# WKV exponentials from one difference per step, and chunk 0 ahead of chunk 1 through the attention

**Trace summary.** One profiled execution on the slowest core, in us unless ns is written; L12 is line 12 of the kernel. 1 busy time (PEld: TensorE's weight loads), 2 busy tenths in 40 slices (PEclk: granted clock), 3 DMA queues, 4 the chain that ended last, 5 costly groups with the idle time before them and its releaser, 6 DMA issues.

```text
span 145.8 us, 1968 instructions
## 1 busy us (share of the span) xinstructions
PE 128.5 (88%) x673; PEld 101.4 (70%) x673; DVE 122.8 (84%) x226; ACT 84.0 (58%) x164; POOL 23.7 (16%) x47
## 2 busy tenths in 40 slices
PE   6999899997898999999999999999998037398992
PEld 6787677784677777777777776777776037296771
DVE  0747979999999998789999959985568997999972
ACT  0736534977258668840875158866688585925400
POOL 3000000000000000000000000100059996862000
PEclk9999999999999999999999999999999955559999
DMA  4999994000000000000000000000000000000004
GB/s 144 309 404 419 424 415 178 0 0 2 0 0 2 0 0 4 0 0 0 0 0 0 4 0 0 0 2 4 0 0 0 0 0 0 0 4 0 0 0 162
DMA packets 4040, 9.03 MB, mean 62 GB/s; under 512 B 576, under 2 KB 2624, under 8 KB 3776
## 3 DMA queue, kind: packets, MB, share of 16 engines
q1 hardware_dynamic: 3024, 8.03, 14.2%
q10 hardware_dynamic: 1008, 0.90, 2.0%
HBM read 8.34 MB, written 0.59 MB: 61 GB/s over the span
## 4 chain that ended last, share of the span: by engine, by line
PE 54%; DVE 32%; issue 5%; ACT 5%; POOL 2%; DVEq 0%; POOLq 0%; ACTq 0%
PE ps L1099 16%; PE ps L1284 11%; PE ps L1366 5%; PE ps L1361 4%; PE ps L1362 4%; PE ps L1125 4%; DVE mx L1037 3%; PE ps L1207 3%; DVE mx L1049 3%; DVE arena L1053 2%; DVE bmax L652 2%; DVE arena L1029 2%; DVE mx L1013 1%; PE ps L1218 1%; DVE arena L772 1%
## 5 line engine op out<-in xcount | busy, mean ns | idle before, releaser
L1207 PE MATMUL ps<-mean_w 128*128 128x128 f32 x94 | 15.9, 336 | 5.9 <-POOL arena L356 2.5
L1207 PEld LDWEIGHTS ps<-mean_w 128*128 128x128 f32 x94 | 15.1, 247 | 6.7 <-POOL arena L356 2.9
L1099 PE MATMUL ps<-xk,wkey 128*128 128x288 f32 x64 | 16.1, 407 | 0.0
L1284 PE MATMUL ps<-front,wval 128*128 128x288 f32 x64 | 16.0, 406 | 0.0
L1099 PEld LDWEIGHTS ps<-xk,wkey 128*128 128x128 f32 x64 | 12.1, 190 | 3.6 <-issue 0.4
L1284 PEld LDWEIGHTS ps<-front,wval 128*128 128x128 f32 x64 | 12.2, 190 | 3.4
L606 ACT ACTIVATE arena<-ps,wrow 128x288 f32<-128x288 f32 x24 | 11.5, 497 | 4.9 <-PE ps L1366 4.9
L1361 PE MATMUL ps<-x_hi,ffn_hi 128*128 128x288 f16 x48 | 12.7, 286 | 0.0
L1362 PE MATMUL ps<-x_hi,ffn_lo 128*128 128x288 f16 x48 | 12.7, 286 | 0.0
L504 ACT ACTIVATE front<-ps 128x288 f32<-128x288 f32 x16 | 6.6, 409 | 8.8 <-PE ps L1099 8.6
L1366 PE MATMUL ps<-x_lo,ffn_hi 128*128 128x288 f16 x48 | 9.8, 286 | 0.0
(11 more groups left out here) (180 smaller groups left out, 315.4 us busy)
## 6 DMA issues: line engine op xcount, KB each, us to landing
wkey<-wkey_dram SPq DMA_DIRECT2D x1, 1024.0 KB, 10.2
wval<-wval_dram SPq DMA_DIRECT2D x1, 1024.0 KB, 12.2
front<-patches_dram ACTq DMA_DIRECT2D x6, 144.0 KB, 4.7
front<-patches_dram SPq DMA_DIRECT2D x1, 864.0 KB, 6.0
front<-wtok_dram SPq DMA_DIRECT2D x6, 128.0 KB, 4.1
ffn_raw<-wgate_dram SPq DMA_DIRECT2D x1, 768.0 KB, 7.9
ffn_raw<-wup_dram SPq DMA_DIRECT2D x1, 768.0 KB, 13.6
ffn_raw<-wdown_dram SPq DMA_DIRECT2D x1, 768.0 KB, 15.0
```

Source lines behind the costliest of these rows:

```text
L1099: last = pe.matmul(dst, w[:, k, m * P:(m + 1) * P], src[:, c, k, :], start=(k == 0), stop=(k == blocks - 1))
L1207: pe.matmul(ps[:, b, 0:P], mean_w[:, :], mean_w[:, :], start=True, stop=True)
L1284: last = pe.matmul(bank(VALB[c] + m), wval[:, k, m * P:(m + 1) * P], hidden[:, k, c * CT:(c + 1) * CT], start=(k == 0), stop=(k == HK - 1))
```

**Old kernel.**

- time, median of 3 runs: 148.53 us (147.9 to 148.68)
- profiled execution: its own time: 147.96 us
- profiled execution: span: 145.8 us
- TensorE matmul busy: 128.5 us (88%)
- VectorE busy: 122.8 us (84%)
- ScalarE busy: 84.0 us (58%)
- GpSimd busy: 23.7 us (16%)
- chain that ended last: TensorE 54%, VectorE 32%, ScalarE 5%

**Reference program.**

```python
def step(carry, kv_t):                     # w = -exp(time_decay), u = time_first
    aa, bb, pp = carry
    kt, vt = kv_t
    ww = u + kt
    qq = jnp.maximum(pp, ww)
    e1 = jnp.exp(pp - qq)
    e2 = jnp.exp(ww - qq)
    y = (e1 * aa + e2 * vt) / (e1 * bb + e2)
    ww2 = pp + w
    qq2 = jnp.maximum(ww2, kt)
    e1b = jnp.exp(ww2 - qq2)
    e2b = jnp.exp(kt - qq2)
    return ((e1b * aa + e2b * vt, e1b * bb + e2b, qq2), y)
...
h = layer_norm(x, ln1_w, ln1_b);  hh = time_shift(h)
k, v = (h * tmk + hh * (1 - tmk)) @ Wk.T, (h * tmv + hh * (1 - tmv)) @ Wv.T
sr = sigmoid((h * tmr + hh * (1 - tmr)) @ Wr.T)
x = x + (sr * wkv(time_decay, time_first, k, v)) @ Wo.T
h = layer_norm(x, ln2_w, ln2_b);  hh = time_shift(h)
kk = square(relu((h * ftmk + hh * (1 - ftmk)) @ Wkey.T))
x = x + sigmoid((h * ftmr + hh * (1 - ftmr)) @ Wrec.T) * (kk @ Wval.T)
```

**Patch.** The kernel before takes three differences per step: `pp_before + w - pp` and `k - pp` for the two exponentials, and `k + u - pp_before` for the bonus. The new kernel takes one, d = k - w - pp_before. Since pp is the larger of pp_before + w and k, the exponentials are exp(-relu(d)) and exp(-relu(-d)), and the bonus is exp(d + w + u). ScalarE forms the two positive parts into `ex`, and adds w + u as the bias of the bonus's Exp, which is now one instruction for each feature block. The order of VectorE's, ScalarE's and TensorE's programs changes as well: most of chunk 1's shift, mixes and key products come behind chunk 0's attention output, the mean-weight copies are split, `block_maxima` moves, the filler products before `receptance(0)` go, and four value products come before the attention output of chunk 1. The variance of the second norm's chunk 0 uses another bank.

```diff
+        bonus = sb("bonus", P, FB)
...
-        OB, VAR2, RECB, KEYB, VALB = (4, 0), (7, 1), (4, 0), (2, 3), (6, 4)
+        OB, VAR2, RECB, KEYB, VALB = (4, 0), (3, 1), (4, 0), (2, 3), (6, 4)
... (ScalarE)
-            def centre_out():
+            def centre_out(ks):
                 act.wait_ge(wo_shift_ready, 1)
-                for k in range(FB):
+                for k in ks:
...
             def exps01(c):
-                act.wait_ge(arg0_ready, FB * (c + 1))
+                act.wait_ge(diff_ready, FB * (c + 1))
+                act.activation(now(ex[0], c), now(gain, c), ACT.Relu).then_inc(arg0_ready, 1)
+                act.activation(now(ex[1], c), now(gain, c), ACT.Relu, scale=-1.0).then_inc(arg1_ready, 1)
+                act.wait_ge(arg0_ready, c + 1)
                 act.wait_ge(arg1_ready, c + 1)
-                act.activation(now(ex01, c), now(ex01, c), ACT.Exp).then_inc(exp01_ready, 1)
+                act.activation(now(ex01, c), now(ex01, c), ACT.Exp, scale=-1.0).then_inc(exp01_ready, 1)

             def gain_out(c):
-                act.wait_ge(diff_ready, FB * (c + 1))
-                act.activation(now(gain, c), now(gain, c), ACT.Exp).then_inc(gain_ready, 1)
+                if c == 0:
+                    act.wait_ge(bonus_vec_ready, 1)
+                for b in range(FB):
+                    act.activation(now(gain, c, b), now(gain, c, b), ACT.Exp, bias=bonus[:, b:b + 1])\
+                        .then_inc(gain_ready, 1)
...
             embed(1, 1)
+            square(0, 1)
             key_out(0)
-            square(0, 1)
             rstd(0, 1)
+            centre_out((0,))
             exps01(0)
-            affine(0, 1)
+            gain_out(0)
             value_out(0)
-            gain_out(0)
             soft_abs(0, 0)
             soft_exp(0, 0)
+            soft_neg(0)
             joint_log(0)
-            soft_neg(0)
+            affine(0, 1)
+            sigmoid_out(0, 0)
+            centre_out((1,))
             hmean_out(0)
             hmean_out(1)
-            sigmoid_out(0, 0)
-            centre_out()
-            key_out(1)
             square(1, 0)
             rstd(1, 0)
+            key_out(1)
             affine(1, 0)
+            value_out(1)
+            soft_neg(1)
+            soft_abs(0, 1)
             exps01(1)
-            soft_abs(0, 1)
-            value_out(1)
+            relu(0, 0)
             gain_out(1)
-            soft_neg(1)
-            soft_abs(1, 0)
+            relu(0, 1)
             soft_exp(0, 1)
-            relu(0, 0)
-            relu(0, 1)
-            joint_log(1)
             relu(0, 2)
             relu(0, 3)
+            joint_log(1)
             relu(0, 4)
             sigmoid_out(0, 1)
             relu(0, 5)
+            soft_abs(1, 0)
+            relu(0, 6)
             soft_exp(1, 0)
-            relu(0, 6)
             square_hidden(0, 0)
             square_hidden(0, 1)
             relu(0, 7)
... (VectorE)
                 for b in range(FB):
-                    dve.scalar_tensor_tensor(now(ex[0], c, b), before(pp, c, b), wneg[:, b:b + 1],
-                                             now(pp, c, b), ALU.add, ALU.subtract).then_inc(arg0_ready, 1)
-                dve.tensor_tensor(now(ex[1], c), now(kp, c), now(pp, c), ALU.subtract).then_inc(arg1_ready, 1)
-
-            def bonus_exponents(c):
-                dve.wait_ge(pp_ready, c + 1)
-                for b in range(FB):
-                    dve.scalar_tensor_tensor(now(gain, c, b), now(kp, c, b), first[:, b:b + 1],
-                                             before(pp, c, b), ALU.add, ALU.subtract).then_inc(diff_ready, 1)
+                    dve.scalar_tensor_tensor(now(gain, c, b), now(kp, c, b), wneg[:, b:b + 1],
+                                             before(pp, c, b), ALU.subtract, ALU.subtract).then_inc(diff_ready, 1)
...
+            dve.tensor_tensor(bonus[:, :], first, wneg[:, :], ALU.add).then_inc(bonus_vec_ready, 1)
+            normalise(0, 0)
             dve.memset(wseg[:, :, :, 1:TP], 0.0).then_inc(wseg_ready, 1)
...
-            normalise(0, 0)
-            block_maxima(0)
             shift(0, 0)
             mix(0, 0, 0)
             mix(0, 0, 1)
             mix(0, 0, 2)
             out_centre()
+            outer_norm(0)
             maxima(0)
-            outer_norm(0)
             exponents(0)
             normalise(0, 1)
-            bonus_exponents(0)
+            block_maxima(0)
             weight_state(0)
-            shift(0, 1)
             denominator(0)
             arrival(0)
             joint(0)
             value_state(0)
-            mix(0, 1, 0)
             logsig(0, 0)
             numerator(0)
+            rwkv(0)
+            shift(0, 1)
+            mix(0, 1, 0)
             mix(0, 1, 1)
-            rwkv(0)
+            residual(0)
             mix(0, 1, 2)
+            outer_norm(1)
+            normalise(1, 0)
             maxima(1)
-            residual(0)
-            block_maxima(1)
-            bonus_exponents(1)
-            normalise(1, 0)
-            exponents(1)
             shift(1, 0)
             mix(1, 0, 0)
+            exponents(1)
+            mix(1, 0, 1)
+            block_maxima(1)
             weight_state(1)
-            mix(1, 0, 1)
             denominator(1)
             arrival(1)
             joint(1)
             value_state(1)
-            outer_norm(1)
             logsig(0, 1)
... (TensorE)
-            def key_head(c):
+            def key_head(c, ms=range(FB)):
...
-                project(wk, xk, KB, k_done, c)
+                for m in ms:
+                    last = product(bank(KB[c] + m), wk, xk, m, c, FB)
+                if m == FB - 1:
+                    last.then_inc(k_done, 1)
... (receptance_head, chunk 1)
                     pe.wait_ge(v_ready, 1)
+                    pe.wait_ge(ln_ready, 2 * CH + 1)
...
-            def warm_mix():
-                pe.wait_ge(dev_ready, 1)
-                warm(WARM_MIX, 4)
... (keys, first call)
                     pe.wait_ge(rneg_ready, CH)
+                    pe.wait_ge(abs_ready, CH)
...
             key_head(0)
+            var1()
             value_head(0)
-            var1()
             receptance_head(0, 0)
             receptance_head(0, 1)
             embed_mean(0)
             embed_mean(1)
             warm_wkv()
-            key_head(1)
             wkv_out(0)
+            key_head(1, (0,))
+            half_var(1, 0)
+            key_head(1, (1,))
+            value_head(1)
             receptance_head(1, 0)
-            half_var(1, 0)
-            value_head(1)
             receptance_head(1, 1)
-            warm_mix()
             receptance(0)
-            keys(0, 0, 5)
-            keys(0, 5, 8)
+            keys(0, 0, 8)
+            values(0, 0, 0, 4)
             wkv_out(1)
-            values(0, 0, 0, 4)
             var2()
             values(0, 0, 4, 8)
             values(0, 1, 0, 8)
```

More of the change, by code:

```diff
@@ L23 @@
 WARM_WKV = 9
-WARM_MIX = 7
 WARM3 = 3
@@ L209, in build @@
                              "gain_ready"))
+        bonus_vec_ready = sem("bonus_vec_ready")
         ev_ready, weight_ready, value_ready, den_ready, bonus_ready, num_ready = (
@@ L805, in denominator @@
             def denominator(c):
-                dve.wait_ge(gain_ready, c + 1)
+                dve.wait_ge(gain_ready, FB * (c + 1))
                 dve.wait_ge(weight_ready, c + 1)
```

**Forecast.** VectorE sets the pace until 46 us, then TensorE's gapless channel mixer decides the end. Earlier chunk 0 work is mostly lost; the variance product starts 0.4 us late, near 60.5 us, giving 148.8 us, range 146.9 to 150.3 us.

**After the run.** The edit cost 1.6% of the run time.

The changed kernel took 150.62 us as a median (150.39 to 150.94) against 148.5 us before, four runs each: a ratio of 1.0157, with a 95% interval of 1.0121 to 1.0192. It is slower by 1.6%, about 2.1 us. The profiled execution took 150.5 us, and its span is 148.7 us against 145.8 us.

A forecast was written before the change was run, and what follows sets the result against it.

The forecast's parts named there:

- the place of the variance product: Channel mixer on TensorE: the change is worth what it moves this product's start, 60.12 us before; the program behind is unchanged.
- chunk 0's output factor: Attention of chunk 0: estimated 3.3 us earlier, at 32.7 instead of 36.02 us.
- the receptance product: Start of TensorE's gapless run through the channel mixer: estimated at 43.4 instead of 46.10 us, 2.7 us earlier.
- VectorE's saving of 1.6 us: Per chunk, VectorE loses the bonus pair (0.94 us) and a 576-column difference (0.75 us), about 1.6 us.
- the lead: The 2.7 us gained at the channel mixer's receptance product, of which little was expected to arrive.
- the added passes: ScalarE, before the WKV exponential: two 576-column passes per chunk, about 0.68 us; in chunk 1 they hold the weight scan until about 47 us.
- The joint subtraction: VectorE, chunk 1: starts at 52.27 us before, gains only half a microsecond; ScalarE's sigmoid waits for it.
- the value products, moved ahead: TensorE, 1.94 us: need the first four squares before the attention output; leave the time between output and variance products open.
- the output product would end near 58.6 us: TensorE, attention output of chunk 1: with this end, the variance product starts near 60.5 us, 0.4 us late.

**Why the prediction missed.**

The main cause of the loss is one swap on TensorE: four value products run ahead of chunk 1's attention output product. Undoing only this brought the changed kernel from 150.62 to 147.89 us, level with the kernel before (ratio 0.9987, 0.9953 to 1.0021), and making only this swap in the kernel before took it from 148.29 to 150.85 us. The traces agree, counted from one mark, the start of the first norm's product of chunk 0: from there to the end of the span the swap costs 2.0 us in the changed kernel (133.4 against 131.4 us) and 2.0 us in the kernel before (133.6 against 131.6 us). The value products put the output product back by 2.1 us in both kernels. The way from it to the variance product (residual, square, fold) is as long as before, 3.9 us from start to start, but nothing fills it any more: TensorE, which used to run the value products there, waits 1.8 us.

The forecast was 148.8 us with a range of 146.9 to 150.3 us; the kernel took 150.62 us. Step by step:

- *That the place of the variance product decides the end, and that what lies behind it is the same.* Right: from there to the end of the span it took 85.9 us before and after.
- *That chunk 0's output factor comes 3.3 us earlier and the receptance product 2.7 us earlier.* Right in direction, too large: counted from the mark they came 2.39 and 1.91 us earlier. VectorE's saving of 1.6 us in chunk 0 was not free time gained, since the weight's block maxima (1.75 us) moved between the running-maximum scan and the weight scan, where the saving arises, and the weight scan still waited 0.25 us for ScalarE's Exp; it came only 0.30 us earlier (12.28 against 12.58 us after the mark). The rest of the lead is two mixes and a subtraction that stepped aside.
- *That the lead is lost in chunk 1 because the added passes hold the weight scan.* Right that the lead is lost, more completely than foreseen; the reason given is not what the trace shows. The scan started 1.6 us later (33.25 against 31.64 us after the mark), but VectorE did not wait for ScalarE there: it came to the scan from the weight's block maxima, which ended at 48.46 us, and ScalarE's Exp ended at 48.49 us, so without the added passes the scan could have started less than 0.1 us sooner. The running-maximum scan of chunk 1 was late already, as its attention key products now stand behind chunk 0's output product: it started 3.55 us later (26.79 against 23.24 us after the mark), and the stretch from it to the weight scan became only 1.94 us shorter (6.46 against 8.40 us). Chunk 1's output factor then started 40.77 us after the mark, against 40.76 us before. The joint subtraction, forecast half a microsecond earlier, came at 38.07 against 38.04 us. A lead of 1.9 us at the receptance product was worth nothing at chunk 1's factor.
- *That the value products, moved ahead, wait for the last Relus and squares, and leave the way to the variance product open.* Right in mechanism: TensorE waited 0.7 us for a Relu, 0.6 us for squares and 1.8 us for the fold. (The first of these is no part of the loss: with only the swap undone it is still 0.7 us.) This is the mis-sized step, and where the prediction failed. From the start of ScalarE's sigmoid to the end of the output product the forecast left 5.4 us (53.2 to 58.6 us); it took 7.0 us (54.10 to 61.10 us). In between lie five steps of ScalarE, from the sigmoid to the receptance's Exp (2.3 us, 54.10 to 56.38 us), 0.6 us from the first square to the first value product, 2.0 us of value products and 2.1 us of output product; the forecast named the Relus, the squares and both products, left out the two receptance passes that stand between, and did not add the steps up. In the kernel before, the way from this sigmoid to the first square already took 1.9 us. ScalarE takes them strictly in the order of its program, as the Trainium skill says of its queue ("PSUM — Partial Sum Buffer", Engine vs sequencer instructions); the trace agrees, with the squares behind a receptance pass and its Exp that no product needed yet.
- *That the output product would end near 58.6 us and the variance product start near 60.5 us.* The latter started at 62.85 us. Of the 2.3 us, 1.6 are the mis-sized queue, and 1.0 are a later start of the whole program (first norm's product at 15.27 instead of 14.23 us); the other steps take 0.3 us off again.

The later start is not the change's doing in any step that could be found. In the six traces that start lies between 14.23 and 15.68 us, and kernels with the same program up to there differ: 15.27 us in the changed kernel, 14.79 us with only the swap undone. In the changed kernel TensorE was first granted full clock at 7.03 us, in the kernel before at 4.48 us, and the first 20 embedding products took 6.23 instead of 5.14 us. The Trainium skill ("TensorE: Matmul & The Clock Gate", What's actually happening) says that the number of matmuls that run at the lower level at a kernel's start varies from run to run; the traces agree, with the first full clock between 3.97 and 7.03 us in the six. In two of the other traces a wait of TensorE for the patches' transfer (0.4 and 0.75 us) adds to the start. Counted without the start, the stage lost 1.86 us (47.58 against 45.72 us from the mark to the variance product); the medians differ by 2.1 us, and how much of the rest is this start was not settled, as only one execution of each kernel has a trace.

The two halves of the change need each other. With the new exponentials alone, in the old order, the kernel took 150.6 us: both weight scans waited for ScalarE (2.3 us together), and the keys waited 0.9 us for a receptance pass behind the added ones. With the new order, the swap included, and the old exponentials it took 154.77 us, where part of the loss was a lower clock after a longer wait. Together, without the swap, they make 147.89 us: what one saves pays for what the other costs, and no gain is left that could be measured.

**What to carry to other kernels.**

Before moving work ahead of a product, ask what that work has been covering: if a chain over other engines starts at the end of the product, the moved work was its filler, and the chain comes back as idle time; here 1.8 us, for 2.0 us of products that were moved. A lead at one point of a program is worth only what arrives at the next meeting of the engines, so follow it to the later of the inputs there; here 1.9 us at the channel mixer's receptance product were 0.0 us at the attention output factor of chunk 1. And add up the queue of the engine that gets the moved work, step by step between the last event and the one that is awaited, rather than only the passes that were added.

**What the runs showed of the hardware.**

With the new order and the old exponentials, a wait of 2.6 us of TensorE was followed by 3.5 us at a mean granted clock of 0.60, while the wait of 1.4 us in the same place of the changed kernel left it at 1.00; a longer wait cost more than its own length (chunk 0's attention output product behind it took 3.59 instead of 2.18 us).

The time at which TensorE is first granted full clock differed by 3.1 us between six executions that begin alike (3.97 to 7.03 us after the span's start), and the same 20 embedding products took 1.1 us longer where it came late (6.23 us with 7.03 us, 5.14 us with 4.48 us). A comparison of kernels that differ by 1 or 2 us has to count from a mark behind this start.

Splitting the bonus's Exp of 576 columns (0.67 and 0.69 us before) into two of 288 columns with a bias each took 0.94 and 0.95 us. The Trainium skill ("ScalarE: Activation LUTs", What ACT_TABLE_LOAD costs) gives an activation 186 ns and 0.833 ns per column, about 93 ns more for a bias given as a 128x1 operand, and an overlap of about 93 ns between neighbours. An estimate from that page is 0.67 us for the one and 0.95 us for the pair; the rows agree.
